# Modulation of the first norm by column halves over two DMA queues, and a new order of gate and up products in the tail

### What is the reference?

```
# first conditioned attention (its opening)
scale, shift = split(emb @ W_emb + b_emb)
xn  = rms_norm(x, g_norm) * (1.0 + scale) + shift
q, k, v = xn @ W_qkv                     # then per-head norms, softmax, output
...                                      # causal attention, adaLN attention (16 heads of 128), GELU FFN
# last block
x_norm  = rmsnorm(x, norm_weight)
gate_up = bitlinear(x_norm, w_gate_up)   # 256 -> 2 x 704, activations rounded to 8 bits, weights ternary
gate, up = split(gate_up)
hidden  = square(relu(gate)) * up
return x + bitlinear(hidden, w_down)     # hidden is scaled by its row maximum and rounded
```

### Which lines change?

`W_emb` is laid out and loaded by column half (scale and shift of columns 0 to 127, then of columns 128 to 255). The first half is issued by SyncE as before, the second by ScalarE after its first table load. TensorE makes scale and shift of half 0, runs one warm-up matmul, then makes scale and shift of half 1, each into a PSUM bank of its own; four warm-up matmuls around this stage become one. VectorE does scale, norm, shift for half 0, then for half 1. In the tail TensorE makes both gate pieces before both up pieces; ScalarE applies ReLU to the first gate piece only and squares both, VectorE applies ReLU to the second, and each product takes one step.

```
-            ("in_w_scale", w_emb[:, 0, :, :], a["w_emb"][0]),
-            ("in_w_shift", w_emb[:, 1, :, :], a["w_emb"][1]),
+            ("in_w_emb0", w_emb[:, 0, :, :, :], a["w_emb"][0]),
...
-            keep_warm(2, 7)
             pe.wait_ge(sem("cond_spread"), 1)
-            for c, name in enumerate(("in_w_scale", "in_w_shift")):
-                loaded(pe, name)
-                for m in range(KD):
-                    last = accumulate(mod_ps[c][:, m, :], [(w_emb[:, c, k, m * P:(m + 1) * P], cond_rep[:, k, :]) for k in range(KD)])
-                last.then_inc(sem("mod1_made"), 1)
-            keep_warm(2, 7)
+            for m in range(KD):
+                loaded(pe, f"in_w_emb{m}")
+                for c in range(2):
+                    accumulate(mod_ps[m][c], [(w_emb[:, m, c, k, :], cond_rep[:, k, :]) for k in range(KD)]).then_inc(sem("mod1_made"), 1)
+                if m == 0:
+                    keep_warm(1, 7)
...
-            for c in (0, 2, 1, 3):
+            for c in range(4):
                 accumulate(gu_ps[c], [(xqT[:, k, :], wguq[:, k, c * FH:(c + 1) * FH]) for k in range(KD)]
                            ).then_inc(sem("gu_made"), 1)
...
             nc.scalar.preload_act_table_set("natural_log_exp_and_others")
+            act.dma_start(w_emb[:, 1, :, :, :], a["w_emb"][1]).then_inc(sem("in_w_emb1"), 16)
...
-            for j in range(2):
-                act.wait_ge(sem("gu_made"), 2 * j + 1)
-                f(rg[:, j * FH:(j + 1) * FH], gu_ps[j], ACT.Relu).then_inc(sem("relu_made"), 1)
-            act.wait_ge(sem("relu_made"), 2)
+            act.wait_ge(sem("gu_made"), 1)
+            f(rg[:, 0:FH], gu_ps[0], ACT.Relu).then_inc(sem("relu_made"), 1)
+            act.wait_ge(sem("relu_made"), 1)
+            f(rg[:, 0:FH], rg[:, 0:FH], ACT.Square).then_inc(sem("relu_squared"), 1)
+            act.wait_ge(sem("second_relu"), 1)
             f(rg[:, FH:F], rg[:, FH:F], ACT.Square).then_inc(sem("relu_squared"), 1)
...
-            dve.wait_ge(sem("rstd0_made"), 1)
+            dve.wait_ge(sem("vector_steps"), at["b_scale_made"])
             for k in range(KD):
-                mark(f"xn_rms{k}", V.scalar_tensor_tensor(xn[:, k, :], xT[:, k, :], g_norm[:, k:k + 1], rstd0[:, :], ALU.mult, ALU.mult
...
+                dve.wait_ge(sem("mod1_made"), 2 * k + 1)
+                mark("xn_scaled", V.scalar_tensor_tensor(xn[:, k, :], mod_ps[k][0], b_scale[:, k:k + 1], xT[:, k, :], ALU.add, ALU.mult
+                                                         ).then_inc(sem("vector_steps"), 1))
+                dve.wait_ge(sem("vector_steps"), at["xn_scaled"])
+                dve.wait_ge(sem("rstd0_made"), 1)
+                mark("xn_rms", V.scalar_tensor_tensor(xn[:, k, :], xn[:, k, :], g_norm[:, k:k + 1], rstd0[:, :], ALU.mult, ALU.mult
+                                                      ).then_inc(sem("vector_steps"), 1))
+                dve.wait_ge(sem("vector_steps"), at["xn_rms"])
+                dve.wait_ge(sem("mod1_made"), 2 * k + 2)
+                V.scalar_tensor_tensor(xn[:, k, :], mod_ps[k][1], b_emb[:, KD + k:KD + k + 1], xn[:, k, :], ALU.add, ALU.add
                                        ).then_inc(sem("xn_made"), 1)
...
             dve.wait_ge(sem("gu_made"), 2)
-            dve.wait_ge(sem("relu_made"), 1)
-            mark("up_gated", V.tensor_tensor(hid[:, first], gu_ps[2], rg[:, first], ALU.mult).then_inc(sem("vector_steps"), 1))
-            dve.wait_ge(sem("vector_steps"), at["up_gated"])
-            mark("hid_made0", V.tensor_tensor(hid[:, first], hid[:, first], rg[:, first], ALU.mult).then_inc(sem("vector_steps"), 1))
-            dve.wait_ge(sem("gu_made"), 4)
-            dve.wait_ge(sem("relu_squared"), 1)
-            mark("hid_made1", V.tensor_tensor(hid[:, second], gu_ps[3], rg[:, second], ALU.mult).then_inc(sem("vector_steps"), 1))
+            V.tensor_scalar(rg[:, second], gu_ps[1], 0.0, None, ALU.max).then_inc(sem("second_relu"), 1)
+            for j, half in enumerate((first, second)):
+                dve.wait_ge(sem("gu_made"), 3 + j)
+                dve.wait_ge(sem("relu_squared"), 1 + j)
+                mark(f"hid_made{j}", V.tensor_tensor(hid[:, half], gu_ps[2 + j], rg[:, half], ALU.mult).then_inc(sem("vector_steps"), 1))
```

More of the change, by code:

```diff
@@ L65 @@
     "pack1": (P, N1), "pack3": (P, N3), "rows": (P, NR), "b_v2": (1, D),
-    "w_emb": (2, P, KD, D), "w_k1": (P, KD, D), "w_qv1": (2, P, KD, D), "w1_fold": (P, KD, D), "w1_apply": (P, KD, D), "w_k2": (P, KD, D), "w_qv2": (P, 2, KD, D), "w_out2": (P, KD, D),
+    "w_emb": (KD, P, 2, KD, P), "w_k1": (P, KD, D), "w_qv1": (2, P, KD, D), "w1_fold": (P, KD, D), "w1_apply": (P, KD, D), "w_k2": (P, KD, D), "w_qv2": (P, 2, KD, D), "w_out2": (P, KD, D),
     "ada_w": (NA, P, KD, ADA), "w_gate_up": (P, KD, 2 * F), "w_down": (P, KB, D),
@@ L96, in build @@
         qkv_b, ffn_b1 = (part(pack3, AT3, n) for n in ("qkv_b", "ffn_b1"))
-        w_emb, w_qkv1, w_qkv2 = sb("w_emb", [P, 2, KD, D]), sb("w_qkv1", [P, 3, KD, D]), sb("w_qkv2", [P, 3, KD, D])
+        w_emb, w_qkv1, w_qkv2 = sb("w_emb", [P, KD, 2, KD, P]), sb("w_qkv1", [P, 3, KD, D]), sb("w_qkv2", [P, 3, KD, D])
         w1_fold, w1_apply = sb("w1_fold", [P, KD, D]), sb("w1_apply", [P, KD, D])
@@ L143, in build @@
         xc = sb("xc", [P, D])
-        emb_room = w_emb[:, :, :, :].rearrange("p c k n -> p (c k n)")
+        emb_room = w_emb[:, :, :, :, :].rearrange("p m c k n -> p (m c k n)")
         z, squares, res, y_gated = (emb_room[:, j * D:(j + 1) * D] for j in range(4))
@@ L171, in bank @@
             return t
-        ss_ps, mod_ps = bank(0, cols=N), [bank(1, KD, N, cols=KD * N), bank(5, KD, N, cols=KD * N)]
+        ss_ps, mod_ps = bank(0, cols=N), [[bank(1, cols=N), bank(5, cols=N)], [bank(4, cols=N), bank(6, cols=N)]]
         kT_ps, qT_ps, v_ps = ps[:, 2:4, 0:N], bank(6, KD, N, cols=KD * N), [bank(0, cols=D), bank(0, cols=D)]
@@ L1176, in layout @@
         "b_v2": b2[None, 2 * D:],
-        "w_emb": i["L0_cond_W_emb"].reshape(KD, P, 2, D).transpose(2, 1, 0, 3),
+        "w_emb": i["L0_cond_W_emb"].reshape(KD, P, 2, KD, P).transpose(3, 1, 2, 0, 4),
         "w_k1": w_qkv1[:, :, 1], "w_qv1": w_qkv1[:, :, 0::2].transpose(2, 0, 1, 3),
```

### Where does the old version spend its time?

The page is one execution under the profiler, slowest core; times in us unless marked ns, Lnnn a source line. Parts: engine busy times, 40 slices in busy tenths (PEclk is TensorE's granted clock), DMA queues, the critical chain, the costliest instruction groups (busy, mean ns, idle before and its releaser), DMA issues.

```text
span 94.3 us, 2057 instructions; the slowest of 8 cores (91.8 to 94.3 us)
## 1 busy us (share of the span) xinstructions
PE 85.3 (90%) x806; PEld 65.8 (70%) x806; DVE 56.9 (60%) x156; ACT 34.1 (36%) x84; POOL 18.4 (20%) x50
## 2 busy tenths in 40 slices
PE   5999989999979899999999999999999899959750
PEld 2387868597659793997599758995986799715240
DVE  0395049605966612555286677947778992786971
ACT  5120478423702240378304621311203587316110
POOL 6386406986000060000000000000000350000000
PEclk9999999999999998888889988888999999999995
DMA  1999989989999999999999999400000000000001
GB/s 39 182 239 332 314 285 370 332 283 373 318 294 338 325 338 321 322 349 342 344 343 322 332 323 351 191 3 0 0 0 0 0 7 0 0 0 0 3 0 56
DMA packets 4044, 18.79 MB, mean 199 GB/s; under 512 B 577, under 2 KB 962, under 8 KB 2754
## 3 DMA queue, kind: packets, MB, share of 16 engines
q1 hardware_dynamic: 3890, 18.59, 61.3%
q10 hardware_dynamic: 144, 0.07, 0.2%
HBM read 18.52 MB, written 0.13 MB: 198 GB/s over the span
## 4 chain that ended last, share of the span: by engine, by line
PE 73%; DVE 13%; ACT 4%; issue 4%; DMA 3%; DVEq 0%; ACTq 0%
PE ps L342 35%; PE ps L563 7%; PE ps L616 4%; PE ps L636 4%; PE ps L552 3%; DMA pack<-in_pack 3%; PE ps L348 3%; PE ps L572 2%; PE ps L414 2%; PE ps L517 2%; PE ps L542 2%; PE ps L432 2%; PE ps L489 1%; ACT vblk L689 1%; PE ps L370 1%
## 5 line engine op out<-in xcount | busy, mean ns | idle before, releaser
L342 PE MATMUL ps<-xmT,w_qkv_g 128*128 128x128 f32 x112 | 14.9, 297 | 0.0
L342 PEld LDWEIGHTS ps<-xmT,w_qkv_g 128*128 128x128 f32 x112 | 14.5, 212 | 0.1
L348 PE MATMUL ps<-warm 128*128 128x512 bf16 x39 | 11.5, 437 | 1.1 <-POOL eps L259 1.1
L342 PE MATMUL ps<-w_qkv_g,xmT 128*128 128x512 f32 x16 | 8.8, 680 | 0.0
L756 ACT ACTIVATE kh<-ps,pack 128x128 f32<-128x128 f32 x16 | 4.6, 371 | 10.5 <-PE ps L342 8.5
L331 POOL TENSOR_TENSOR xc<-mod,rows 128x256 f32<-128x256 f32 x1 | 0.7, 730 | 36.6 <-DVE mod L899 36.6
L348 PEld LDWEIGHTS ps<-warm 128*128 128x128 bf16 x39 | 4.1, 110 | 5.1 <-issue 1.4
L955 DVE TENSOR_TENSOR qh<-ps,pack 128x512 f32<-128x512 f32 x4 | 2.8, 692 | 6.5 <-PE ps L342 6.5
L563 PE MATMUL ps<-w_out,aT 128*128 128x256 f32 x24 | 6.7, 427 | 0.0
L342 PE MATMUL ps<-ada_w,cond_rep 128*128 128x256 f32 (+1 forms) x28 | 6.4, 357 | 0.0
L563 PEld LDWEIGHTS ps<-w_out,aT 128*128 128x128 f32 x24 | 4.9, 210 | 1.2 <-issue 0.5
(11 more groups left out here) (199 smaller groups left out, 159.2 us busy)
## 6 DMA issues: line engine op xcount, KB each, us to landing
w_qkv_g<-in_w_qkv SPq DMA_DIRECT2D x4, 1536.0 KB, 28.5
w_out<-in_w_out SPq DMA_DIRECT2D x2, 1024.0 KB, 34.7
w_ff<-in_w_ff SPq DMA_DIRECT2D x2, 1024.0 KB, 40.8
ada_w<-in_ada_w SPq DMA_DIRECT2D x3, 512.0 KB, 10.0
wgu<-in_w_gate_up SPq DMA_DIRECT2D x1, 1408.0 KB, 28.2
rows<-in_rows SPq DMA_DIRECT2D x1, 1152.0 KB, 13.7
wdn<-in_w_down SPq DMA_DIRECT2D x1, 768.0 KB, 35.4
w_emb<-in_w_emb SPq DMA_DIRECT2D x2, 256.0 KB, 4.5
```

The lines of the kernel that those rows point to most:

```text
L342: last = mm(dst, w, m, start=(k == 0), stop=(k == len(pairs) - 1))
L348: mm(ps[:, b, :], warm[:, :], warm[:, :].unsqueeze(1).broadcast_to([P, 4, P]), start=True, stop=True)
```

### What were the times without the change?

| | |
|---|---|
| time, median of 3 runs | 96.58 us (96.55 to 96.68) |
| time of the profiled execution | 95.97 us |
| its span, slowest core (core 3) | 94.3 us |
| spans of all cores | 91.8 to 94.3 us |
| PE / DVE / ACT busy | 85.3 / 56.9 / 34.1 us |
| chain that ended last | PE 73%, DVE 13%, ACT 4%, issue 4%, DMA 3% |
| DMA | 18.79 MB, mean 199 GB/s over the span |

### What did the forecast say?

Bound by a serial opening: modulation weights land, PE makes scale and shift, DVE finishes xn, PE projects keys. Sum 0.55 - 0.15 + 0.02, or 0.4 to 0.45 us less: 96.15 us, range 95.6 to 96.85.

### Did it help?

Run time went up by 1.7%.

The changed kernel took 97.64 us (median of 9 runs, 97.03 to 98.45) against 96.35 us for the kernel before in the same comparison (10 runs): a ratio of 1.0172, interval 1.0094 to 1.0251. It is slower by 1.3 to 1.7 us (1.29 by the medians, 1.66 by the ratio), where 0.4 us less had been forecast. Medians and ranges are of all runs, while a ratio with its interval leaves out executions in which one die took longer at a lower granted clock, or which were over 1.5% above the fastest.

The account below looks back on a forecast made before the run.

Parts of the forecast that it names:

- ScalarE issues the second half at about 2.1 us, behind its table load: Opening: the second W_emb transfer starts behind the table load, about 2.1 instead of 1.65 us, on another queue.
- The second transfer lands about 4.5 us after its issue, at 6.6 us, and nothing else moves: Opening: second W_emb half lands at 6.6 us against 6.4 before, which takes 0.1 to 0.2 us back.
- strongest counter-case: Opening: ScalarE's transfer shares DMA engines, lands near 7.6; PE waits a microsecond more, 97.0 us; chance of slower 0.16.
- The warm-up matmuls taken out: Opening, on TensorE: the prediction gave the removed warm-ups no term, neither gain nor cost.
- Finishing xn by column halves gives 0.5 to 0.6 us: Opening: the first half of the key projection (0.58 us) runs before xn half 1 is ready, giving 0.5 to 0.6 us.
- The tail gains 0.0 to 0.05 us: Tail: ScalarE's square (0.50 us) and one product replace two DVE products in a row (0.53 each); gain 0.0 to 0.05.
- What is saved or lost in the opening reaches the end: After the opening: the chain is nearly all PE and waits for no transfer, so time saved should reach the end.

### Why was the prediction wrong?

The main cause of the measured outcome is the place of one transfer, and it works in two stages. ScalarE issues the second half of `W_emb` at 0.83 us, beside the input pack, ahead of the first half. The pack then lands at 3.99 instead of 3.45 us and the first modulation matmul starts at 6.29 instead of 5.49 us (medians of eight cores), while the second half, not needed yet, lands 0.9 to 2.9 us ahead of the first. With these pauses, and without the two warm-up matmuls that used to follow the sum of squares, TensorE stays at its lower level of 1.2 GHz on six of eight cores: eight modulation instructions take 2.05 us there and 1.13 us on the other two. VectorE's key step, with which this opening ends, starts 1.74 us later, the tail gives 0.17 us back, and the kernel is 1.3 to 1.7 us slower. With SyncE issuing both halves the kernel took 0.9982 of the time before; with the transfers as changed and four warm-ups more on TensorE it took 1.0004; with only the second transfer moved to ScalarE in the old kernel, 1.06 us more than before (4 runs, no interval). So the misplaced transfer starts the loss, and the low clock carries most of it: the modulation starts 0.80 us later and its sixteen instructions take 1.32 us longer (3.56 against 2.24 us), of which 1.74 us are left at the key step.

Point by point:

- *ScalarE issues the second half at about 2.1 us, behind its table load.* Wrong, and the step that failed first. The table load ran from 0.80 to 2.08 us and the issue at 0.83: ScalarE's queue passed the transfer on while the engine still loaded. So the order of the two instructions in the program was not their order in time.
- *The second transfer lands about 4.5 us after its issue, at 6.6 us, and nothing else moves.* Wrong. It landed 3.0 to 4.3 us after its issue at 0.83 us, so at 3.8 to 5.1 us. In its sum the transfer cost only its own late start, and others never waited for it; the pack and the first half, on which the whole opening hangs, did. Its strongest counter-case had the mechanism nearly right (sharing of the DMA engines) but the wrong victim, the second half at 7.6 us; it was the first half that came late. The 97.0 us that it gave for that case lay outside its own range, which ended at 96.85. Nor does the figure of 4.5 us, the median of the two loads of `W_emb` by SyncE right behind the pack, hold for one issued later: with the transfer held back to 2.33 us, behind the table load in truth, the second half took 6.0 to 7.6 us to land, as SyncE's own loads of that size behind the first did (5.9 to 7.6 us), and the kernel took 96.67 against 93.85 us. The Trainium skill, *DMA: Bandwidth & Descriptors*, section "Issuing engines are not separate DMA queues", says that transfers issued by the scalar, sync or gpsimd engine run on the same 16 DMA engines and interleave. By that rule a transfer issued beside the pack can delay it; the trace agrees, with the pack at 3.99 against 3.45 us.
- *The warm-up matmuls taken out were left out of the sum.* Wrong by omission, and the larger part of the loss once the transfers were late. Four became one; the sum counted neither a gain nor a cost. In one execution of the changed kernel, two cores began the modulation at 6.66 and 6.72 us; the one whose modulation ran at 2.4 GHz started the key step at 12.37 us, the one at 1.2 GHz at 14.55 us. The Trainium skill, *TensorE: Matmul & The Clock Gate*, Part 1, "What's actually happening", says that the throttled state is the default and that activity releases it. The trace agrees: warm-ups of 512 columns take 0.45 us each in the opening and 0.23 us in the tail.
- *Finishing xn by column halves gives 0.5 to 0.6 us.* Right in kind, too large. With SyncE issuing both halves and two warm-ups back behind the sum of squares, the stretch from the second eight modulation instructions to the end of the key projection took 2.53 to 2.91 us over the eight cores (median 2.59), against 2.83 to 2.87 before: about 0.2 us, 0.34 on the best core. The last half of xn is ready no earlier after the second half of the weights than before (three dependent VectorE steps, the last starting 1.42 us behind the start of those eight on that core); only the first half of the projection moves ahead of it, and the second half alone takes 0.71 us, not the 0.58 of an even share.
- *The tail gains 0.0 to 0.05 us.* The direction was right, the size was 0.17 (from 3.24 to 3.07 us, within 0.01 on every core of the two executions). The prediction set ReLU, square, product equal to ReLU, product, product, at 0.53 us a product. But the two products left are independent of each other and take 0.96 us together, where three steps in a row stood before, two of them dependent.
- *What is saved or lost in the opening reaches the end.* Right: 1.74 us lost at the key step less 0.17 us in the tail make 1.57, inside what the two ways of comparing gave (1.29 by the medians, 1.66 by the ratio). In an execution of the changed kernel on another chip, six cores whose key steps lay between 11.62 and 14.55 us all took 77.88 to 77.95 us from there to the end.

What stays open: how the loss divides is not exact, since delay and clock act through each other and the cores differ by more than a microsecond in one execution. Which cores stay at the lower level is not explained: neither the length of the pause nor the time of the sum of squares tells it. On the other chip the changed kernel was slower by its medians (95.76 against 93.85 us), but its ratio of 1.0069 (0.9996 to 1.0142) does not show it, and only three of eight cores were slow in the profiled execution. The kernel before was profiled on one chip alone, so positions in the opening are compared across chips. A gain of the column halves with both faults undone is likely (0.9963, 0.9924 to 1.0002) and not proved.

### What carries over to other kernels?

Before a transfer is moved to another queue, look at what is in flight when it will be issued, and price the delay of those transfers, the ones the start hangs on above all; here the second queue's transfer, needed second, landed 0.9 to 2.9 us ahead of the one needed first. Issue loads in the order in which they are needed, and don't use the time that the first loads took for a later one (3.1 us for the first of 256 KB, 6.2 to 7.6 us for those behind it, in one trace). Don't trust a table load to hold back a DMA issue that stands behind it: look for the issue in the timeline. Held back by a semaphore it went out at 2.33 us, behind loads needed later, and the kernel took 96.67 us, more than the 95.76 us of the change beside it: an issue can be too late as well as too early. In an opening where TensorE is still at its lower level, a pause can cost twice, once by itself and once by the slow matmuls behind it (two of eight cores with every warm-up in place, six of eight with three fewer). So warm-ups that fill a wait are removed only together with the wait.

### What did the runs show of the hardware that was not expected?

- A DMA issue behind a table load in ScalarE's program started 0.03 us after the load began (0.83 against 0.80 us) and not at its end at 2.08 us.
- The granted clock of the rows read 1.00 through stretches in which eight matmul instructions took 2.05 us and through those in which they took 1.05 to 1.13 us.
- Two cores of one execution with the same program and nearly the same pause (1.25 and 1.30 us) came out of it at different levels, one at 2.4 GHz, the other at 1.2 GHz for another 25 instructions, 2.18 us apart at the key step. With nine warm-ups instead of seven at the start, and two behind the sum of squares, all eight cores were fast, one of them after a pause of 1.27 us.
- A 256 KB transfer issued at 2.33 us on ScalarE's queue needed 6.0 to 7.6 us to land, and those that SyncE issued between 1.70 and 3.60 us needed 5.9 to 7.6 us; the one issued at 1.23 us, behind the pack alone, needed 3.0 to 4.1 us.
- A 256 KB transfer issued at 0.83 us on ScalarE's queue landed within 3.0 to 4.3 us, while SyncE's, issued at 1.22 us, needed 4.8 to 5.6 us beside it.
- Two independent VectorE products of 128x352 took 0.96 us together, while one alone took 0.53 us.
